# Weighing the values in two halves of 256 columns inside an attention loop on one NeuronCore

## The chip, the cores and the metric

The kernel runs on one core of one Trainium2 chip. The metric is the device time of one launch in microseconds (us), the median over runs. Engines are named as in the profile: PE is TensorE's matmuls, PEld its weight loads, ACT ScalarE, DVE VectorE, POOL GpSimd, SP the engine that issues most DMAs.

## The reference, cut to what matters

A post-norm transformer block in fp32: attention with a clipped relative position bias, a layer norm, a routed expert layer of single-head attentions, another norm. Only the attention is touched by the change. It has batch 4, 16 heads, length 2048 and head width 16, so 64 pairs of batch and head:

```python
qh = qh / math.sqrt(d)
scores = jnp.einsum('bhid,bhjd->bhij', qh, kh)
rel = jnp.clip(pos[None, :] - pos[:, None], -K, K) + K          # K = 64
bias_r = jnp.einsum('bhid,rd->bhir', qh, rel_pe)
bias = jnp.take_along_axis(bias_r, jnp.broadcast_to(rel[None, None], (b, h, l, l)), axis=-1)
attn = jax.nn.softmax(scores + bias, axis=-1)
out = jnp.einsum('bhij,bhjd->bhid', attn, vh)
```

## The kernel before

The attention handles one pair (batch, head) per step. A step has 16 tiles t of 128 positions, and each tile has four units u, each with up to 512 columns. Three pieces of work from neighbouring pairs are interleaved in one hand-written order for each engine.

Pass 1, pair s: for a tile of 128 queries, the scores against all 2048 keys go into two PSUM tiles of two banks, ps_a (units 0 and 1) and ps_b (units 2 and 3) (pass1_bank, lines 367 and 372). VectorE takes the maximum of ps_a (line 325) and of ps_b with the bias added, which also writes the two blocks near the diagonal to SBUF (line 331). Both PSUM tiles have a single buffer.

Pass 2, the pair before (for the first LAG = 3 tiles, the pair before that one): for a tile n of 128 keys, the transposed scores with all 2048 queries, with the maximum already subtracted through two extra rows, are computed in four units of 512 columns. Each goes into one bank of a ring of three (pass2_far, line 401; the two blocks near the diagonal are transposed from SBUF by pass2_win, line 416). ScalarE takes the exponential of each unit from the ring to SBUF (probs, line 263), which frees the bank. probs has two buffers of four units, for even and odd n.

The weighing (weigh, line 458) multiplies the exponentials of the tile before, four chunks of 512 queries, with V (16 columns and a column of ones). The four chunks use four column groups of the array, so they run side by side; in fp32 each is two matmul instructions, 8 in all. They accumulate in ps_acc over the 16 tiles of a pair. It comes after the second unit (u == 1) of each tile. After the last, ScalarE copies ps_acc out (line 284).

Odd and even pairs use rows 0 to 63 and rows 64 to 127 of the array. From tile LAG on, pass 1 of one pair and pass 2 of the other therefore use different halves of its rows; in tiles 0 to 2 both use the same half.

For the next pair, bias_pair (line 436) makes the bias products of two tiles after the last unit of each even tile, in a bank of the same ring; ScalarE copies them out (line 269), and SP writes them to DRAM and reads them back skewed. After tile 0, the maxima of the pair are turned (turn_shift, line 443), also through the ring, copied by ScalarE (lines 277, 278) and sent by DMA to two rows of the queries; GpSimd adds them to the stored blocks (line 232).

The order of the ring is a table (ring_places) from which both engines compute their semaphore counts: a unit's count in ring_used is its place in that order, and TensorE waits before each unit until the bank's last user was read. The weighing waits until the fourth unit of the tile before was read, and signals av_done, for which ScalarE waits before it writes the same buffer of probs two tiles later, and before it copies ps_acc. Steps 2 to 61 run in a hardware loop of four steps on every engine.

Of the kernel before, what the change touches and what calls it, by code (L numbers as in the profile page):

```python
# [19 lines left out]
NT = L // P  # L20
# [4 lines left out]
CH = 512  # L25
# [3 lines left out]
VW = D + 1  # L29
# [30 lines left out]
def attention(nc, q_parts, ka_parts, kb_parts, pe_parts, values, skew, heads_out, turns, x_rows):  # L60
# [4 lines left out]
    with ExitStack() as ctx:  # L65
# [8 lines left out]
        v_head = [sb(f"v_head{j}", [P, NT, VW], F32) for j in range(SLOTS)]  # L74
# [3 lines left out]
        probs = sb("probs", [P, 8, CH], F32)  # L78
# [11 lines left out]
        ps_acc = ps("ps_acc", [P, CH], F32)  # L90
# [11 lines left out]
        ring_used = sem("ring_used")  # L102
# [6 lines left out]
        av_done = sem("av_done")  # L109
# [143 lines left out]

        @block.scalar
        def _(act):
            def exps(s, t):
                n = (t - LAG) % NT
                r = s - 1 if t >= LAG else s - 2
                for u, c in enumerate(chunks(n)):
                    if u == 0 and not (isinstance(r, int) and r == 0 and n < 2):  # L260
                        act.wait_ge(av_done, NT * r + n - 1)
                    act.wait_ge(ring_ready, count(s, "exp", t, u))
                    act.activation(probs[:, 4 * (n % 2) + c, :], ps_ring[bank("exp", t, u)][:, :], ACT.Exp).then_inc(ring_used, 1)  # L263

            def keep_bias(s, t):
                act.wait_ge(ring_ready, count(s, "bias", t))
                if begins(s) >= 0:
                    act.wait_ge(skew_written, 16 * (NC * s + t // TC + 1))
                act.activation(bias_rows[:, t:t + 2, :], ps_ring[bank("bias", t)][:, :].rearrange("p (t r) -> p t r", t=2),  # L269
                               ACT.Copy).then_inc(ring_used, 1)  # L270

            def keep_shift(s):
                act.wait_ge(ring_ready, count(s, "shift"))
                if begins(s) > 1:
                    act.wait_ge(shift_loaded, 32 * (s - 1))
                out = ps_ring[bank("shift")][0:NT, 0:P]
                act.activation(shift_hi[:, :], out, ACT.Copy)
                act.activation(shift_all[:, :], out, ACT.Copy).then_inc(ring_used, 1)

            def keep_acc(s):  # L280
                act.wait_ge(av_done, NT * (s + 1))
                if begins(s) > 0:
                    act.wait_ge(acc_stored, 16 * NC * s)
                act.activation(acc[:, :], ps_acc[:, :], ACT.Copy).then_inc(acc_kept, 1)  # L284

            def step(s):
                for t in range(NT):
                    if has_exp(s, t):
                        exps(s, t)
                    if t == LAG and begins(s) > 1:  # L290
                        keep_acc(s - 2)
                    if t % 2 == 0 and has_pair(s, 1):
                        keep_bias(s, t)
                    if t == 0 and begins(s) > 0 and has_pair(s, -1):
                        keep_shift(s)

            act.wait_ge(const_done, 1)
            act.dma_start(skew[:, 0:P * RB].rearrange("t (p w) -> p t w", w=RB), s_win[:, 2:2 + NT, :]).then_inc(zero_done, 16)
            act.dma_start(skew[:, P * RB:SK_TILE].rearrange("t (p w) -> p t w", w=P + 1),
                          s_win[:, 2:2 + NT, 0:P + 1]).then_inc(zero_done, 16)  # L300
            for s in (-1, 0, 1):
                step(s)
            with act.Fori(0, LOOPS) as i:
                for k in range(SLOTS):
                    step(SLOTS * i + 2 + k)
            for s in range(NH - 2, NH + 2):
                step(s)
# [50 lines left out]
        def _(pe):  # L358
# [48 lines left out]
            def pass2_win(k, t, u, done):  # L407
                n = (t - LAG) % NT
                r = k - 1 if t >= LAG else k - 2
                c = chunks(n)[u]  # L410
                out, last = ps_ring[bank("exp", t, u)], None
                for q in range(c * TC, (c + 1) * TC):
                    if side(q, n) is None:
                        w = window_blocks(q).index(n)
                        at = (q - c * TC) * P
                        last = pe.transpose(out[:, at:at + P], s_win[:, 2 + NT * (r % 2) + q, w * P:(w + 1) * P], ident[:, :])  # L416
                if done:
                    last.then_inc(ring_ready, 1)
# [11 lines left out]
            def bias_pair(s, k, t):  # L430
                g, j = slot(k + 1)
                rows = rows_of(k + 1, KROWS)
                free_ring(s, "bias", t)
                out = ps_ring[bank("bias", t)]
                for h in range(2):
                    last = pe.matmul(out[:, h * RB:(h + 1) * RB], q_st[j][rows, (t + h) * P:(t + h + 1) * P], pe_st[rows, :],  # L436
                                     start=True, stop=True)
                last.then_inc(ring_ready, 1)
# [3 lines left out]
                free_ring(s, "shift")  # L442
                pe.transpose(ps_ring[bank("shift")][0:NT, 0:P], neg_max[:, :], ident[:, :]).then_inc(ring_ready, 1)

            def weigh(s, k, t, fill):

                n = (t - 1 - LAG) % NT
                r, kr = (s - 1, k - 1) if t > LAG else (s - 2, k - 2)
                if t == 0:
                    pe.wait_ge(ring_used, before(s))  # L450
                else:
                    pe.wait_ge(ring_used, count(s, "exp", t - 1, 3))
                if n == 0:
                    pe.wait_ge(v_loaded[kr % SLOTS], 16 * fill)
                    if not isinstance(r, int) or r > 0:
                        pe.wait_ge(acc_kept, r)
                for c in range(NC):
                    last = pe.matmul(ps_acc[32 * c:32 * c + VW, :], v_head[kr % SLOTS][:, n, :], probs[:, 4 * (n % 2) + c, :],  # L458
                                     start=n == 0, stop=n == NT - 1)
                last.then_inc(av_done, 1)  # L460

            def step(s, k, fills):

                if has_pair(s, 1):
                    pe.wait_ge(loaded[(k + 1) % SLOTS], 96 * fills[2])
                for t in range(NT):
                    for u in range(4):
                        if has_exp(s, t):
                            pass2_open(s, t, u)
                            win = has_win(t, u)  # L470
                            if win and u == 2:
                                pass2_win(k, t, u, False)
                            pass2_far(k, t, u, not (win and u == 1))
                        if has_pair(s, 0):
                            pass1_bank(s, k, t, u)
                        if u == 1:
                            if has_exp(s, t) and win:
                                pass2_win(k, t, u, True)
                            if has_weigh(s, t):
                                weigh(s, k, t, fills[0])  # L480
                    if t % 2 == 0 and has_pair(s, 1):
                        bias_pair(s, k, t)
                    if t == 0 and begins(s) > 0 and has_pair(s, -1):
                        turn_shift(s)

# [14 lines left out]
SLOTS = 4  # L500
# [3 lines left out]
def side(tile, n):  # L504

    return next((right for right, m in far_blocks(tile) if m == n), None)


def chunks(n):

    mid = list(dict.fromkeys(((n - 1) % NT // TC, n // TC)))
    rest = [c for c in range(NC) if c not in mid]
    if len(mid) == 1:
        mid.append(rest.pop())
    return [rest[0], *mid, rest[1]]


def begins(s):
    return s if isinstance(s, int) else 2


def has_pair(s, ahead):
    return not isinstance(s, int) or 0 <= s + ahead < NH


def has_exp(s, t):
    return has_pair(s, -1) if t >= LAG else has_pair(s, -2)


def has_weigh(s, t):  # L530
    return has_pair(s, -1) if t > LAG else has_pair(s, -2)


def ring_places():


    units = []
    for t in range(NT):
        units += [("exp", t, u) for u in range(4)]
        units += [("bias", t)] if t % 2 == 0 else []  # L540
        units += [("shift",)] if t == 0 else []
    return {unit: (at + (at > 5) + (at > 40)) % 3 for at, unit in enumerate(units)}

# [4 lines left out]
def bank(*unit):  # L548
    return RING[unit]
# [8 lines left out]
def before(s):  # L558

    if isinstance(s, int):  # L560
        return sum(len(in_step(k)) for k in range(-1, s))
    return before(2) + len(RING) * (s - 2)


def count(s, *unit):

    return before(s) + in_step(s).index(unit) + 1
# [1141 lines left out]
```

## Time and profile before

| | |
|---|---|
| median of 3 runs | 4938.15 us (4910.52 to 4951.98) |
| the profiled execution | 4928.0 us |
| its span, first to last instruction | 4926.3 us |
| granted TensorE clock, mean of the span | 0.858 |
| PE busy | 4168.3 us (85%) |
| ACT busy | 2803.1 us (57%) |
| DVE busy | 2936.9 us (60%) |

The span is the time of the program on the profiled core; busy is the union of an engine's instructions. The granted clock is a share of the full 2.4 GHz: 1.00 in a stretch is full speed, 0.50 is 1.2 GHz, a value between is a mixture over time. Matmuls are pipelined, so their durations overlap; what a step of TensorE costs is read from start to start. In the timeline, rows in square brackets show the idle time before an instruction and what ended it; rows of like instructions in sequence are merged (x8).

### The profile page before, as it was taken

Reading aid. Unit: us, or ns where it says so; the run is one execution under the profiler, and the core shown is the slowest. Engines: PE = TensorE matmul, PEld = TensorE weight load, DVE = VectorE, ACT = ScalarE, POOL = GpSimd, SP = SyncE. Lnnn points to the kernel's source line nnn. Section 1 sums busy time; section 2 is a strip of 40 time slices with the busy share of each in tenths; the row PEclk is TensorE's granted clock in tenths of the full one; section 3 lists DMA queues with packets and bytes.
Section 4 is the critical chain, followed back from the end, with each engine's and each line's share of the span. In section 5 each row is a group of like instructions: output and inputs, shape, how many; then the busy total and the mean of one; then the engine's idle time right before and its main releaser. Section 6 shows DMA issues by size and latency. Waiting matters only on the chain. (4 is left out here: it accounts for less than half of the span.)

```text
span 4926.3 us, 80624 instructions
## 1 busy us (share of the span) xinstructions
PE 4168.3 (85%) x25116; PEld 2097.5 (43%) x25116; DVE 2936.9 (60%) x4411; ACT 2803.1 (57%) x5420; POOL 799.2 (16%) x693
## 2 busy tenths in 40 slices
PE   7516999999999999999999999999999999673684
PEld 4313444444444444444444444444444444263463
DVE  3225766666666666657666666666666666166544
ACT  4312766666666666667666666666666666410253
POOL 0000111111111111111111111111111111031574
PEclk9765998988998898979898989898989898885797
DMA  6666333333433333333333333333434341171255
GB/s 203 202 194 157 101 101 93 93 93 93 100 96 96 92 97 93 98 91 100 89 104 89 97 95 99 93 93 93 101 90 101 93 103 59 34 269 58 80 134 131
DMA packets 412761, 529.34 MB, mean 107 GB/s; under 512 B 27904, under 2 KB 368528, under 8 KB 401040
## 3 DMA queue, kind: packets, MB, share of 16 engines
q1 hardware_dynamic: 377968, 482.72, 36.3%
q0 software_dynamic: 13312, 20.98, 2.3%
q10 hardware_dynamic: 21024, 19.93, 1.3%
q8 instruction: 240, 3.93, 0.3%
q14 instruction: 217, 1.78, 0.1%
HBM read 281.46 MB, written 245.21 MB: 107 GB/s over the span
## 5 line engine op out<-in xcount | busy, mean ns | idle before, releaser
L263 ACT ACTIVATE a_probs<-a_ps_ring 128x512 f32<-128x512 f32 x4096 | 2271.6, 600 | 1302.1 <-PE a_ps_ring L401 1166.9
L331 DVE CUSTOM_DVE_ANT_1 a_s_win<-a_ps_b,a_bias_win 128x1024 f32<-128x1024 f32 x960 | 1175.8, 1225 | 1060.1 <-PE a_ps_b L372 1059.7
L325 DVE TENSOR_REDUCE a_maxima<-a_ps_a 128x1 f32<-128x1024 f32 x1024 | 1251.8, 1222 | 225.7 <-PE a_ps_a L372 124.4
L458 PE MATMUL a_ps_acc<-a_probs,a_v_head 128*17 128x512 f32 x8192 | 1209.5, 665 | 8.8 <-ACT a_acc L284 7.8
L232 POOL TENSOR_TENSOR a_s_win<-a_s_win,a_neg_max 128x1024 f32<-128x1024 f32 (+2 forms) x320 | 487.6, 1545 | 3245.1 <-DVE a_neg_max L340 3245.1
L401 PE MATMUL a_ps_ring<-a_q_st,a_kb 50*128 50x512 f32 (+3 forms) x2048 | 857.8, 434 | 165.1 <-ACT a_probs L263 69.7
L401 PE MATMUL a_ps_ring<-a_q_st,a_ka 50*128 50x512 f32 (+3 forms) x2304 | 910.2, 447 | 65.8 <-ACT a_probs L263 37.9
L401 PEld LDWEIGHTS a_ps_ring<-a_q_st,a_ka 50*128 50x128 f32 x2304 | 412.5, 199 | 747.6 <-ACT a_probs L263 611.2
L372 PE MATMUL a_ps_a<-a_ka,a_q_st 48*128 48x512 f32 (+3 forms) x1664 | 708.7, 450 | 10.6 <-DVE a_maxima L325 10.3
L401 PEld LDWEIGHTS a_ps_ring<-a_q_st,a_kb 50*128 50x128 f32 x2048 | 410.9, 201 | 614.2 <-ACT a_probs L263 354.6
L372 PE MATMUL a_ps_b<-a_kb,a_q_st 48*128 48x256 f32 (+3 forms) x1664 | 614.7, 380 | 0.9 <-DVE a_maxima L331 0.7
L416 PE MATMUL a_ps_ring<-a_ident,a_s_win 128*128 128x128 f32 x2048 | 542.0, 328 | 0.0
L416 PEld LDWEIGHTS a_ps_ring<-a_ident,a_s_win 128*128 128x128 f32 x2048 | 237.4, 148 | 490.4 <-issue 273.8
L269 ACT ACTIVATE a_bias_rows<-a_ps_ring 128x512 f32<-128x512 f32 x512 | 307.8, 601 | 161.2 <-PE a_ps_ring L436 149.7
L372 PEld LDWEIGHTS a_ps_b<-a_kb,a_q_st 48*128 48x128 f32 x1664 | 349.8, 210 | 26.1 <-DVE a_maxima L331 6.4
L436 PE MATMUL a_ps_ring<-a_pe_st,a_q_st 48*128 48x256 f32 x1024 | 245.5, 323 | 124.5 <-DMA a_kb<-between_kb_parts 93.2
L372 PEld LDWEIGHTS a_ps_a<-a_ka,a_q_st 48*128 48x128 f32 x1664 | 322.5, 197 | 14.5 <-DVE a_maxima L325 14.3
L372 PE MATMUL a_ps_a<-a_kb,a_q_st 48*128 48x512 f32 (+3 forms) x768 | 317.3, 426 | 0.5 <-DMA a_kb<-between_kb_parts 0.5
L367 PE MATMUL a_ps_b<-a_ka,a_q_st 48*128 48x256 f32 x1024 | 308.8, 302 | 0.0
L436 PEld LDWEIGHTS a_ps_ring<-a_pe_st,a_q_st 48*128 48x128 f32 x1024 | 193.8, 207 | 164.2 <-issue 93.5
L372 PE MATMUL a_ps_b<-a_ka,a_q_st 48*128 48x512 f32 (+3 forms) x640 | 245.0, 395 | 2.4 <-DVE a_maxima L331 2.4
L458 PEld LDWEIGHTS a_ps_acc<-a_probs,a_v_head 128*17 128x17 f32 x8192 | 140.2, 97 | 192.4 <-issue 148.1
(203 smaller groups left out, 2934.9 us busy)
## 6 DMA issues: line engine op xcount, KB each, us to landing
between_skew<-a_bias_rows SPq DMA_DIRECT2D x256, 512.0 KB, 5.6
a_bias_win<-between_skew SPq DMA_DIRECT2D x128, 512.0 KB, 3.8
a_bias_win<-between_skew SPq DMA_DIRECT2D x128, 384.0 KB, 3.6
a_ka<-between_ka_parts SPq DMA_DIRECT2D x64, 272.0 KB
between_q_parts<-p_parts SPq DMA_DIRECT2D x32, 512.0 KB
between_kb_parts<-p_parts SPq DMA_DIRECT2D x32, 512.0 KB
a_q_st<-between_q_parts SPq DMA_DIRECT2D x64, 256.0 KB
a_kb<-between_kb_parts SPq DMA_DIRECT2D x64, 256.0 KB
```

The costliest lines, as they stand in the source:

```text
L232: pool.tensor_tensor(tiles, tiles, shift, ALU.add).then_inc(win_shifted, 1)
L263: act.activation(probs[:, 4 * (n % 2) + c, :], ps_ring[bank("exp", t, u)][:, :], ACT.Exp).then_inc(ring_used, 1)
L269: act.activation(bias_rows[:, t:t + 2, :], ps_ring[bank("bias", t)][:, :].rearrange("p (t r) -> p t r", t=2), ACT.Copy).then_inc(ring_used, 1)
L325: dve.tensor_reduce(maxima[buf][:, t, 0:1], ps_a[:, :], AX.X, ALU.max).then_inc(max_a, 1)
L331: dve.tensor_tensor_reduce(out=kept, in0=ps_b[:, :].rearrange("p (a w) -> p a w", a=2), in1=bias_win[:, 0:t + 2:t + 1, :], scale=1.0, scal ...
L367: last = pe.matmul(out[:, CH:CH + RB], lhs, ka[j][rows, t * P:t * P + RB], start=True, stop=True)
L372: last = pe.matmul(out[:, col:col + many * P], lhs, src[rows, n * P:(n + many) * P], start=True, stop=True)
L401: last = pe.matmul(out[:, at * P:to * P], src[rows, n * P:(n + 1) * P], q_st[j][rows, (q0 + at) * P:(q0 + to) * P], start=True, stop=True)
L416: last = pe.transpose(out[:, at:at + P], s_win[:, 2 + NT * (r % 2) + q, w * P:(w + 1) * P], ident[:, :])
L436: last = pe.matmul(out[:, h * RB:(h + 1) * RB], q_st[j][rows, (t + h) * P:(t + h + 1) * P], pe_st[rows, :], start=True, stop=True)
L458: last = pe.matmul(ps_acc[32 * c:32 * c + VW, :], v_head[kr % SLOTS][:, n, :], probs[:, 4 * (n % 2) + c, :], start=n == 0, stop=n == NT - 1)
```

## The change

The weighing of a tile is made in two halves. Each of the four chunks is cut in columns 0 to 255 and 256 to 511; the first half comes after unit 1, the second after unit 3. Each half is 8 matmul instructions of 256 columns. The waits stand before the first half, the signal after the second; only the very first matmul of a pair clears the accumulator's flags. The bias products of even tiles move from after unit 3 to after unit 1, ahead of the first half of the weighing; ScalarE's copy of them moves to between the second and third exponential, and the ring's order follows. The copy of ps_acc stands after the fourth exponential as before.

```diff
-            def exps(s, t):
+            def exps(s, t, units):
...
-                for u, c in enumerate(chunks(n)):
+                for u in units:
+                    c = chunks(n)[u]
...
                     if has_exp(s, t):
-                        exps(s, t)
+                        exps(s, t, (0, 1))
+                    if t % 2 == 0 and has_pair(s, 1):
+                        keep_bias(s, t)
+                    if has_exp(s, t):
+                        exps(s, t, (2, 3))
                     if t == LAG and begins(s) > 1:
                         keep_acc(s - 2)
-                    if t % 2 == 0 and has_pair(s, 1):
-                        keep_bias(s, t)
...
-            def weigh(s, k, t, fill):
+            def weigh(s, k, t, half, fill):
...
+                cols = slice(half * CH // 2, (half + 1) * CH // 2)
+                if half == 0:
+                    pe.wait_ge(ring_used, before(s) if t == 0 else count(s, "exp", t - 1, 3))
+                if half == 0 and n == 0:
...
                 for c in range(NC):
-                    last = pe.matmul(ps_acc[32 * c:32 * c + VW, :], v_head[kr % SLOTS][:, n, :], probs[:, 4 * (n % 2) + c, :],
-                                     start=n == 0, stop=n == NT - 1)
-                last.then_inc(av_done, 1)
+                    last = pe.matmul(ps_acc[32 * c:32 * c + VW, cols], v_head[kr % SLOTS][:, n, :], probs[:, 4 * (n % 2) + c, cols],
+                                     start=n == 0 and half == 0, stop=n == NT - 1 and half == 1)
+                if half == 1:
+                    last.then_inc(av_done, 1)
...
-                        if u == 1:
-                            if has_exp(s, t) and win:
-                                pass2_win(k, t, u, True)
-                            if has_weigh(s, t):
-                                weigh(s, k, t, fills[0])
-                    if t % 2 == 0 and has_pair(s, 1):
-                        bias_pair(s, k, t)
+                        if has_exp(s, t) and win and u == 1:
+                            pass2_win(k, t, u, True)
+                        if u == 1 and t % 2 == 0 and has_pair(s, 1):
+                            bias_pair(s, k, t)
+                        if u % 2 and has_weigh(s, t):
+                            weigh(s, k, t, u // 2, fills[0])
...
-        units += [("exp", t, u) for u in range(4)]
+        units += [("exp", t, u) for u in range(2)]
         units += [("bias", t)] if t % 2 == 0 else []
+        units += [("exp", t, u) for u in range(2, 4)]
         units += [("shift",)] if t == 0 else []
```

## Rows read from the trace of the kernel before

**Rows 1.** The page's 40 slices: TensorE's granted clock in tenths of full speed.
```profile
PEclk9765998988998898979898989898989898885797
```

**Rows 2.** Stretches (length, busy of PE PEld DVE ACT POOL, clock, DMA); turns of the shift.
```profile
492.00:4280.00 3788.00, 3533.07 (x21152) 1656.21 (x21150) 2422.61 (x3059) 2493.21 (x4749) 506.07 (x378) 0.89 0.37 92
2298.00:2352.00 54.00, 50.65 (x337) 24.04 (x335) 38.81 (x49) 38.92 (x76) 7.97 (x7) 1.00 0.42 105
2352.00:2376.00 24.00, 23.18 (x95) 11.12 (x94) 10.89 (x14) 12.17 (x25) 6.63 (x5) 0.57 0.41 80
2376.00:2412.00 36.00, 32.71 (x223) 14.77 (x223) 26.48 (x32) 25.87 (x49) 0.00 (x0) 1.00 0.34 102
...
L443 PE MATMUL a_ps_ring<-a_ident,a_neg_max x64: 269/277/384, 443.1 to 4214.8; 128*16 128x128 f32 x64
...
2298.15 0.28 PE L443 MATMUL a_ps_ring<-a_ident,a_neg_max 128*16 128x128 f32 x1
...
2352.24 0.28 PE L443 MATMUL a_ps_ring<-a_ident,a_neg_max 128*16 128x128 f32 x1
```

**Rows 3.** Timeline (start us, us, engine line op): a pair's first tiles; the loop's end.
```profile
2353.21 0.50 PE L401 MATMUL a_ps_ring<-a_q_st,a_kb 50*128 50x512 f32 x1 [0.70 <-ACT a_bias_rows L269]
...
2355.40 1.91 PE L458 MATMUL a_ps_acc<-a_probs,a_v_head 128*17 128x512 f32 x8
...
2361.36 1.91 PE L458 MATMUL a_ps_acc<-a_probs,a_v_head 128*17 128x512 f32 x8
...
2414.14 0.49 PE L401 MATMUL a_ps_ring<-a_q_st,a_kb 50*128 50x512 f32 x1 [3.40 <-issue]
```

**Rows 4.** Timeline at full clock: an even tile, an odd tile, a step without a wait.
```profile
2399.98 0.50 PE L401 MATMUL a_ps_ring<-a_q_st,a_ka 50*128 50x512 f32 x1
...
2403.45 0.50 PE L401 MATMUL a_ps_ring<-a_q_st,a_ka 50*128 50x512 f32 x1
...
2403.79 0.40 PE L401 MATMUL a_ps_ring<-a_q_st,a_kb 50*128 50x512 f32 x1
...
2403.99 2.15 ACT L263 ACTIVATE a_probs<-a_ps_ring 128x512 f32<-128x512 f32 x4 [0.82 <-PE a_ps_ring L401]
2404.03 0.39 PE L401 MATMUL a_ps_ring<-a_q_st,a_kb 50*128 50x512 f32 x1
...
2405.06 0.44 PE L416 MATMUL a_ps_ring<-a_ident,a_s_win 128*128 128x128 f32 x2
...
2405.43 1.05 PE L458 MATMUL a_ps_acc<-a_probs,a_v_head 128*17 128x512 f32 x8
...
2406.41 0.49 PE L401 MATMUL a_ps_ring<-a_q_st,a_ka 50*128 50x512 f32 x1
...
2475.97 0.39 PE L372 MATMUL a_ps_a<-a_kb,a_q_st 48*128 48x512 f32 x1
...
2476.29 0.44 PE L416 MATMUL a_ps_ring<-a_ident,a_s_win 128*128 128x128 f32 x2
```

**Rows 5.** Timeline at 1.2 GHz: tiles after the third of a pair.
```profile
2366.66 1.91 PE L458 MATMUL a_ps_acc<-a_probs,a_v_head 128*17 128x512 f32 x8
...
2369.39 0.62 PE L401 MATMUL a_ps_ring<-a_q_st,a_ka 50*128 50x512 f32 x1
...
2369.82 0.62 PE L401 MATMUL a_ps_ring<-a_q_st,a_ka 50*128 50x512 f32 x1
...
2370.35 0.72 PE L372 MATMUL a_ps_a<-a_kb,a_q_st 48*128 48x512 f32 x1
2371.00 0.69 PE L416 MATMUL a_ps_ring<-a_ident,a_s_win 128*128 128x128 f32 x2
2371.62 1.91 PE L458 MATMUL a_ps_acc<-a_probs,a_v_head 128*17 128x512 f32 x8
2373.46 0.79 PE L401 MATMUL a_ps_ring<-a_q_st,a_ka 50*128 50x512 f32 x1
...
2374.05 0.53 PE L401 MATMUL a_ps_ring<-a_q_st,a_ka 50*128 50x512 f32 x1
```

More of the change, by code:

```diff
@@ L443, in turn_shift @@
                 pe.transpose(ps_ring[bank("shift")][0:NT, 0:P], neg_max[:, :], ident[:, :]).then_inc(ring_ready, 1)
-            def weigh(s, k, t, fill):
+            def weigh(s, k, t, half, fill):
                 n = (t - 1 - LAG) % NT
                 r, kr = (s - 1, k - 1) if t > LAG else (s - 2, k - 2)
[L449 to L453, printed above, removed]
+                cols = slice(half * CH // 2, (half + 1) * CH // 2)
+                if half == 0:
+                    pe.wait_ge(ring_used, before(s) if t == 0 else count(s, "exp", t - 1, 3))
+                if half == 0 and n == 0:
                     pe.wait_ge(v_loaded[kr % SLOTS], 16 * fill)
```

## The prediction

> **What bounds the kernel now.** I read the page's slices first: in the middle ones, which are the attention, the granted clock wavers between 8 and 9 tenths and falls to 7 [rows 1]. Then I asked for stretches [rows 2]. From 492 to 4280 us TensorE is busy for 3533 of 3788 us (93%), VectorE for 2423, ScalarE for 2493, and the mean clock is 0.89. TensorE is the bound, and it has two speeds. One pair of 16 tiles, from 2298.15 to 2352.24 (two turns of the shift, line 443), takes 54.0 us with the clock at 1.00, all of it. The 64 turns lie between 443.1 and 4214.8 us, which gives 3771.7 / 63 = 59.9 us for a pair on average. So an average pair loses 5.9 us against a full-clock pair. Of that, the loop of four pairs ends with 3.40 us in which TensorE does nothing [rows 3], 0.85 us a pair. The other 5.05 us are the lower clock.
>
> Where does it fall, and what does a tile cost there? From 2352 to 2376 us the mean clock is 0.57, then 1.00 again [rows 2]. The fall comes around the start of a pair: after the shift is turned, TensorE waits 0.70 us for ScalarE [rows 3]; the loop's 3.40 us pause is the other place. At 1.2 GHz the weighings start at 2355.40, 2361.36, 2366.66 and 2371.62 [rows 3, 5]: tiles of 5.96, 5.30 and 4.96 us, mean 5.41, with TensorE busy 23.18 of the 24 us [rows 2]. A full-clock tile takes 54.0 / 16 = 3.375. The difference is 2.03 us, so 5.05 / 2.03 = 2.5 tiles of 16 run at the lower clock.
>
> At full clock the timeline [rows 4] shows two kinds of tile. An odd tile (2403.45 to 2406.41) takes 2.96, an even one with the bias products (2399.98 to 2403.45) takes 3.47. While the unbroken weighing runs (2405.43 to 2406.41, 0.98 us), ScalarE empties the ring and then idles 0.82 us; after it TensorE runs ahead and waits for ScalarE to empty a bank. Neither is full: each waits for the other by turns.
>
> **What the change costs and saves.** Steps of TensorE from start to start, full clock [rows 4]: third unit 0.34 (2403.45 to 2403.79), fourth 0.24 (to 2404.03), first 0.24 taken as the fourth, second with the change to the transposes 0.32 (2475.97 to 2476.29, where nothing is waited for), transposes 0.37 (2405.06 to 2405.43), weighing 0.98: 2.49 us of work in an odd tile of 2.96, so 0.47 is wait. An even tile has 0.24 more work (the two 256-column products, as many columns as a unit): 2.73 of 3.47.
>
> *Added, full clock.* The 8 matmuls of a weighing become 16 of half the columns, with 8 more weight loads of 17 columns. The weighing takes 0.98 us at 2.4 GHz and 1.84 at 1.2 (2371.62 to 2373.46) [rows 4, 5]; if only the streaming part doubles, that part is 0.86 and 0.12 is a fixed tail, so the second half costs another 0.12. The second half stands between score products, another shape of the array: the step ahead of it takes 0.32 instead of 0.24 (+0.08), the unit after it 0.34 instead of 0.24 (+0.10). Sum 0.30 a tile. The bias products go from between two units of their own shape to between the transposes and the weighing: +0.10 and +0.08 on even tiles.
>
> The Trainium skill (TensorEngine Tiling (Array Packing), Key Properties) says that a change of tiling mode drains the engine. By that rule the change, which adds two changes of shape to each tile and two more to even ones, is pure cost to TensorE; the trace agrees with some 0.1 us for each side, which is what the sum already has.
>
> *Saved, full clock.* ScalarE needs 2.15 us for four exponentials [rows 4] and 0.60 for the bias copy. TensorE would need 2.49 + 0.30 = 2.79 on odd tiles and 2.73 + 0.48 = 3.21 on even ones, both above ScalarE's 2.15 and 2.75, and no bank is asked for before its reader is done, since half a weighing now stands between each two units. VectorE is busy for 38.81 us of a full-clock pair [rows 2], 2.43 a tile, also less. So the waits go and TensorE's work is the tile: 2.96 to 2.79 and 3.47 to 3.21, 8 of each a pair: 3.4 us off 54.0. Of the 0.70 us at the turn of the shift I take off 0.4, as the second half now lies ahead of the turn. A full-clock pair: 50.2 us, or 3.14 a tile. If no wait went, it would be 54.0 + 8 x 0.30 + 8 x 0.48 = 60.2; nothing in the rows keeps the waits, so I take 50.2.
>
> *At the lower clock there is no wait to save.* The step ahead of the transposes takes 0.65 (2370.35 to 2371.00) against 0.43 for a plain one (2369.39 to 2369.82): +0.22. The unit after a weighing takes 0.59 (2373.46 to 2374.05): +0.16. With the tail 0.12 that is 0.50 a tile, and 0.38 more on even tiles, 0.19 on average [rows 5]. A tile goes from 5.41 to 6.10 us, 2.96 above a full-clock one.
>
> *At nothing:* the last accumulator copy (ScalarE, after the fourth unit of tile 3) now waits for the second half, but TensorE wants it only after two more units; if that cover went, 0.60 us once a pair. The write of a tile's bias rows on SP's queue is released by the copy, now half a tile earlier; the reads and loads behind it keep their order. POOL's shift waits for ring counts at the turn, which come no later than the turn itself. The semaphore for the weighing comes at the fourth unit, ahead of the first unit of the next tile, which ScalarE waits for anyway.
>
> **What decides is how many tiles run at the lower clock.** With n of 16, a pair takes 50.2 + 0.85 + 2.96 n. Break-even with 59.9 is n = 3.0. Two things pull apart. Falls should be fewer: the 0.70 us wait shrinks and half a weighing fills the turn, so mainly the pause at the loop's end is left, one pair in four. But rises should be much rarer. The rows show the clock back not in the 5.96 us tile, nor in the 5.30, but after the 4.96 one [rows 2, 3, 5], at the point where TensorE had worked through an unbroken 1.84 us of weighing. Changed tiles at this clock take 5.5 us at best (4.96 + 0.50), their weighing comes in pieces of 0.98 us, and drains stand between. They look like the tiles in which the clock stayed low. The ends are n = 1 (rises as before, falls only at the loop) and n = 16 (no rise). Since the changed tile is nearest to the rows in which it stayed low, I take a stay of about 20 tiles after each loop pause: n = 5 on average.
>
> **Sum.** A pair: 50.2 + 0.85 + 14.8 = 65.9, 5.95 more than 59.9; times 64 is +381. Profiled execution 4928 us, its span 4926.3; the median of the runs is 4938.15, 10 above. 4926 + 381 = 5307, say 5310.
>
> **Rivals.**
> 1. *The clock stays low for most of the loop.* n = 8: 74.7 us, +949, about 5880. n = 16: +2466, about 7390. For: no changed tile is as short as the one after which it rose. Against: the score products of both halves of the array still overlap after tile 3.
> 2. *The clock pattern stays* (n = 2.5): 58.5 a pair, -93, about 4835; n = 3 gives the old time.
> 3. *The clock falls less and rises as before* (n = 1): 54.0 a pair, -377, about 4550. It decides for faster as soon as n is under 3.0. For: TensorE's waits, and one of the two places of the fall, go. Against: the stretches at half clock show TensorE busy throughout, so absence of waits did not lift it.
> The Trainium skill (TensorE: Matmul & The Clock Gate, Part 1) says that activity releases the clock and idleness throttles it. By its plain reading rival 3 holds; the trace agrees on the fall after idle time but shows half clock at 23.18 busy of 24 us.
> 4. *Waits stay at full clock* (60.2 us a pair, or 3.76 a tile, n = 2.5): 60.2 + 0.85 + 2.5 x 2.34 = 66.9, +448, about 5370. Against: the waits of [rows 4] are ScalarE's, which has less work than TensorE.
>
> **Chances.** Forecast, n between 3.2 and 6.5: 0.38. Rival 1: 0.23. Rival 2: 0.12, split between faster and about even. Rival 3: 0.23. Rival 4: 0.04. About 1% is what can be told from no change. Faster 0.27, within 1% 0.08, slower 0.65. The range reaches from close to rival 3 to beyond n = 8: 4600 to 6300.
>
> **What would show it.** Line 458 with 16384 matmuls of 256 columns. Full-clock tiles of about 2.8 and 3.2 us, ScalarE's idle time before its exponentials split in small parts; a full-clock pair near 50 us. Low-clock tiles near 6 us. A mean clock of 0.8 or less over the attention, falls chiefly at the loop's end, each with a long stay. I am wrong if the mean clock is 0.89 or higher, or if full-clock tiles don't shorten.

## The result, and the profile after

| | before | changed |
|---|---|---|
| median of 4 runs | 4939.31 us (4910.52 to 4951.98) | 5309.77 us (5246.73 to 5418.51) |
| span of the profiled execution | 4926.3 us | 5416.8 us |
| granted clock, mean of the span | 0.858 | 0.74 |
| PE busy | 4168.3 us | 4877.0 us (90%) |
| ACT busy | 2803.1 us | 2937.1 us (54%) |
| DVE busy | 2936.9 us | 2935.6 us (54%) |

The changed kernel takes 1.068 times as long (95% interval 1.057 to 1.079). That ratio goes by the two shorter runs of the changed kernel, since a run over 1.5% above the fastest of its kernel is set apart as slow; by the medians it is 1.075. Its four runs scatter over 172 us, those of before over 41; the profiled one is the longest of the four, which has to do with the clock, as will be seen. So the readings below are by the pair and the tile.

The granted clock in 40 slices, from the page of the changed kernel (against [rows 1]):

```profile
PEclk9755598897979597887789657557859555776697
```

And the weighing's group, from its costliest groups of instructions:

```profile
L460 PE MATMUL a_ps_acc<-a_probs,a_v_head 128*17 128x256 f32 x16384 | 1616.5, 474 | 0.4 <-ACT a_probs L264 0.4
```

Single slices now stand at 5 tenths, which is 1.2 GHz from end to end. The stretches of the changed kernel (length, busy us and instructions of PE, PEld, DVE, ACT, POOL, granted clock, DMA share, GB/s; against [rows 2]):

```profile
492.00:4777.00 4285.00, 4239.41 (x29360) 2069.62 (x29356) 2425.39 (x3063) 2633.91 (x4759) 506.45 (x380) 0.74 0.33 82
704.40:756.70 52.30, 52.30 (x468) 26.74 (x464) 38.40 (x50) 40.76 (x75) 8.04 (x6) 1.00 0.42 108
541.10:631.50 90.40, 90.40 (x467) 42.31 (x463) 39.49 (x50) 42.59 (x75) 8.03 (x6) 0.50 0.25 63
...
4200.00:4670.00 470.00, 470.00 (x2398) 220.86 (x2397) 204.72 (x254) 219.95 (x388) 45.73 (x34) 0.50 0.22 58
```

Its turns of the shift, one group for the whole span (count, first and last times, form):

```profile
L446 PE MATMUL a_ps_ring<-a_ident,a_neg_max x64: 276/278/385, 442.7 to 4711.9; 128*16 128x128 f32 x64
```

A pair at full clock takes 52.3 us instead of 54.0: the change makes the kernel faster there, and TensorE is busy for all of it. A pair wholly at 1.2 GHz takes 90.4 us, also with TensorE busy for all of it. The mean pair is (4711.9 - 442.7) / 63 = 67.8 us, 7.9 more than the 59.9 before. With a mean clock of 0.74, 2 x 0.26 x 4285 = 2230 us of that stretch run at 1.2 GHz; at 90.4 / 16 = 5.65 us a tile these are 394 of 1024 tiles, 6.2 of 16. One stay alone lasts past the 470 us of the last stretch.

The timeline of the changed kernel at full clock, an odd and an even tile (against [rows 4]):

```profile
769.93 0.49 PE L404 MATMUL a_ps_ring<-a_q_st,a_ka 50*128 50x512 f32 x1
...
770.26 0.39 PE L404 MATMUL a_ps_ring<-a_q_st,a_ka 50*128 50x512 f32 x1
...
770.59 0.63 PE L460 MATMUL a_ps_acc<-a_probs,a_v_head 128*17 128x256 f32 x8
...
771.15 0.50 PE L404 MATMUL a_ps_ring<-a_q_st,a_ka 50*128 50x512 f32 x1
...
772.78 0.50 PE L404 MATMUL a_ps_ring<-a_q_st,a_ka 50*128 50x512 f32 x1
...
773.32 2.41 ACT L264 ACTIVATE a_probs<-a_ps_ring 128x512 f32<-128x512 f32 x4 [0.39 <-PE a_ps_ring L404]
...
776.01 0.50 PE L404 MATMUL a_ps_ring<-a_q_st,a_ka 50*128 50x512 f32 x1
```

The odd tile takes 772.78 - 769.93 = 2.85 us (2.96 before), the even one 776.01 - 772.78 = 3.23 (3.47 before). No row of TensorE has a wait, and ScalarE waits 0.39 us at a time instead of 0.82. Half a weighing, 0.56 us, stands where TensorE used to run ahead of ScalarE.

Now the two places at which the clock fell before (against [rows 3]), the turn of the shift and the end of the loop, in the changed kernel:

```profile
756.70 0.28 PE L446 MATMUL a_ps_ring<-a_ident,a_neg_max 128*16 128x128 f32 x1
756.91 0.50 PE L404 MATMUL a_ps_ring<-a_q_st,a_kb 50*128 50x512 f32 x1
...
1273.47 0.49 PE L404 MATMUL a_ps_ring<-a_q_st,a_kb 50*128 50x512 f32 x1 [2.41 <-issue]
...
1275.90 1.06 PE L460 MATMUL a_ps_acc<-a_probs,a_v_head 128*17 128x256 f32 x8
```

The stretch behind it:

```profile
1280.00:1336.00 56.00, 56.00 (x288) 26.98 (x291) 23.72 (x31) 26.53 (x48) 5.57 (x4) 0.50 0.30 69
```

At the turn there is no wait left (0.70 us before). At the end of the loop TensorE still does nothing for 2.41 us, and directly behind it the half weighing takes 1.06 us instead of 0.63, the mark of 1.2 GHz, which then lasts for these 56 us. Call the time from a fall of the clock to its next rise a stay. In the trace's record of the granted clock, from 492 us to the last turn, the kernel before falls 37 times: 23 times within 3.0 us behind a turn and 14 times in or just behind the pause at the loop's end. Its median stay is 20 us, its longest 58. The changed kernel falls 15 times, 13 of them at the loop's end and 2 behind a turn; its median stay is 65 us, its longest 481. One more stay, which begins at 288 us, ahead of the loop, ends at 473 us before and at 680 us in the changed kernel.

Last, tiles at 1.2 GHz (against [rows 5]):

```profile
563.90 0.79 PE L404 MATMUL a_ps_ring<-a_q_st,a_ka 50*128 50x512 f32 x1
...
564.49 0.63 PE L404 MATMUL a_ps_ring<-a_q_st,a_ka 50*128 50x512 f32 x1
...
565.05 1.06 PE L460 MATMUL a_ps_acc<-a_probs,a_v_head 128*17 128x256 f32 x8
...
566.04 0.79 PE L404 MATMUL a_ps_ring<-a_q_st,a_ka 50*128 50x512 f32 x1
...
566.63 0.31 PE L404 MATMUL a_ps_ring<-a_q_st,a_kb 50*128 50x128 f32 x1
...
568.90 0.79 PE L404 MATMUL a_ps_ring<-a_q_st,a_ka 50*128 50x512 f32 x1
...
574.51 0.79 PE L404 MATMUL a_ps_ring<-a_q_st,a_ka 50*128 50x512 f32 x1
```

The odd tile takes 5.00 us, the even one 5.61. A half weighing takes 0.99 us (565.05 to 566.04), two of them 1.98 against 1.84 whole; the unit behind it 0.59 against 0.43; the step ahead of it 0.56 against 0.43.

### The profile page after: what moved, and what is told of

The parts are those of the page before. It is cut to its first block and busy times, and to the rows that moved or that the text cites. A ratio compares the mean times of both kernels' runs of the same rounds, so it can differ in the third digit from the quotient of the medians.

```text
span 5416.8 us, 97009 instructions
## 1 busy us (share of the span) xinstructions
PE 4877.0 (90%) x33308; PEld 2511.7 (46%) x33308; DVE 2935.6 (54%) x4411; ACT 2937.1 (54%) x5420; POOL 799.4 (15%) x693
## 5 line engine op out<-in xcount | busy, mean ns | idle before, releaser
L264 ACT ACTIVATE a_probs<-a_ps_ring 128x512 f32<-128x512 f32 x4096 | 2324.7, 596 | 1571.4 <-PE a_ps_ring L404 1267.3
L460 PE MATMUL a_ps_acc<-a_probs,a_v_head 128*17 128x256 f32 x16384 | 1616.5, 474 | 0.4 <-ACT a_probs L264 0.4
L404 PE MATMUL a_ps_ring<-a_q_st,a_ka 50*128 50x512 f32 (+3 forms) x2304 | 1031.2, 504 | 19.1 <-DMA a_q_st<-a_shift_lo 19.1
L404 PE MATMUL a_ps_ring<-a_q_st,a_kb 50*128 50x512 f32 (+3 forms) x2048 | 914.9, 480 | 32.1 <-issue 31.6
L404 PEld LDWEIGHTS a_ps_ring<-a_q_st,a_ka 50*128 50x128 f32 x2304 | 475.4, 233 | 604.2 <-ACT a_probs L264 395.0
L375 PE MATMUL a_ps_b<-a_kb,a_q_st 48*128 48x256 f32 (+3 forms) x1664 | 695.8, 424 | 0.9 <-DVE a_maxima L334 0.8
L419 PE MATMUL a_ps_ring<-a_ident,a_s_win 128*128 128x128 f32 x2048 | 605.3, 363 | 0.0
L460 PEld LDWEIGHTS a_ps_acc<-a_probs,a_v_head 128*17 128x17 f32 x16384 | 289.0, 101 | 358.3 <-issue 140.6
L375 PEld LDWEIGHTS a_ps_b<-a_kb,a_q_st 48*128 48x128 f32 x1664 | 402.1, 242 | 49.4 <-DVE a_maxima L334 6.3
L439 PE MATMUL a_ps_ring<-a_pe_st,a_q_st 48*128 48x256 f32 x1024 | 316.5, 397 | 99.0 <-DMA a_kb<-between_kb_parts 95.4
```

Source lines behind the costliest of these rows:

```text
L375: last = pe.matmul(out[:, col:col + many * P], lhs, src[rows, n * P:(n + many) * P], start=True, stop=True)
L404: last = pe.matmul(out[:, at * P:to * P], src[rows, n * P:(n + 1) * P], q_st[j][rows, (q0 + at) * P:(q0 + to) * P], start=True, stop=True)
L460: last = pe.matmul(ps_acc[32 * c:32 * c + VW, cols], v_head[kr % SLOTS][:, n, :], probs[:, 4 * (n % 2) + c, cols], start=n == 0 and half = ...
```

## The experiments

The theory: the low clock begins where TensorE is idle, 0.70 us at the turn or 3.40 us at the loop's end; it ends more rarely once the weighing is cut in two pieces with other work and drains between; so the change has fewer falls and longer stays. The experiments ask which part of the change does what, and whether the pause is the cause. All ratios are to the kernel before on the same chip.

### Which part lengthens the stays

**Halves only.** The weighing as changed, the bias products, their copy and the ring's order as before.

```diff
-                        if u == 1 and t % 2 == 0 and has_pair(s, 1):
-                            bias_pair(s, k, t)
                         if u % 2 and has_weigh(s, t):
                             weigh(s, k, t, u // 2, fills[0])
+                    if t % 2 == 0 and has_pair(s, 1):
+                        bias_pair(s, k, t)
```

> Only the weighing is split; the bias products, their copy and the ring's order stand as in the kernel before. My theory (at 1.2 GHz the pieces of the weighing, with drains between, keep the clock from rising): falls chiefly at the loop's pause, long stays, a mean clock under 0.80 and 5150 to 5350 us. Rival A (the moved bias products are what lengthens the stays): about 4940 us with stays of some 20 us as before. A full-clock pair: between 52 and 54 us, since ScalarE's bias copy comes late again.

Measured: 6289.62 us (6220.97 to 6318.96), ratio 1.271 (1.260 to 1.282). The side was right, the size not: this is the slowest kernel of the study, and rival A's 4940 us is out. Two stretches of this kernel:

```profile
492.00:5612.00 5120.00, 5060.76 (x28866) 2404.64 (x28870) 2457.98 (x3057) 2587.47 (x4671) 499.01 (x374) 0.56 0.27 68
...
670.00:1860.00 1190.00, 1179.27 (x6262) 553.77 (x6263) 534.21 (x662) 563.35 (x1013) 104.39 (x78) 0.50 0.26 66
```

Its timeline at the turn of the shift:

```profile
512.31 0.28 PE L444 MATMUL a_ps_ring<-a_ident,a_neg_max 128*16 128x128 f32 x1
513.18 0.50 PE L402 MATMUL a_ps_ring<-a_q_st,a_kb 50*128 50x512 f32 x1 [0.59 <-ACT a_bias_rows L270]
...
516.60 1.05 PE L458 MATMUL a_ps_acc<-a_probs,a_v_head 128*17 128x256 f32 x8
```

The wait at the turn is still there (0.59 us, for the bias copy), and at 516.60 the half weighing takes 1.05 us: the clock has fallen. Of its 16 falls 12 come at the turn. One stay covers the 1190 us of the second stretch, some 13 pairs, and the median stay is 157 us. So the cut weighing makes the stays long, and the moved bias products were what saved the changed kernel from the falls at the turn. I had not separated the two when I expected 5150 to 5350.

**Bias products only.** The changed kernel with the weighing whole (`cols = slice(0, CH)`), after the second unit.

> Only the bias products move (with their copy and place in the ring); the weighing is whole, 8 matmuls of 512 columns after the second unit. My theory: stays of some 20 us as before, mean clock near 0.86, 4900 to 5000 us. Rival A (the moved bias products lengthen the stays): 5250 to 5350 us.

Measured: 5071.39 us (4958.28 to 5121.27), no interval; mean clock 0.84 from 492 to 4344 us. A little above my band, far below rival A's. 39 falls, 25 at the turn, 14 at the loop's end, median stay 31 us. At this turn TensorE waits only 0.25 us, and the clock falls all the same. The parts need each other: neither alone keeps the clock up at the turn.

**Both halves together.** The 16 matmuls of 256 columns one behind the other.

```diff
-                        if u % 2 and has_weigh(s, t):
-                            weigh(s, k, t, u // 2, fills[0])
+                        if u == 1 and has_weigh(s, t):
+                            weigh(s, k, t, 0, fills[0])
+                            weigh(s, k, t, 1, fills[0])
```

> The changed kernel with both halves of the weighing one behind the other after the second unit: the same 16 matmuls of 256 columns and the same weight loads, but no score products between them, so two changes of shape a tile fewer. My theory: the clock behaves as before, 4920 to 5030 us. Rival B (more and smaller matmuls and weight loads are the cost, wherever they stand): 5250 to 5350 us.

Measured: 5026.97 us (4987.73 to 5122.86), ratio 1.020 (1.012 to 1.027), at the upper end of my band; rival B's 5250 us is out. 31 falls, 17 of them at the turn, median stay 31 us again, the longest 109 us:

```profile
492.00:4272.00 3780.00, 3603.53 (x28882) 1958.81 (x28880) 2391.55 (x3059) 2471.42 (x4673) 498.26 (x373) 0.86 0.37 93
```

The same instructions and the same weight loads, and the stays of hundreds of microseconds are gone. What lengthens them is the place of the second half, between score products, not the number of matmuls.

### Is the pause the cause of the falls

**The changed kernel without the loop.** The four pairs of the loop written out for all 60 steps on each engine.

```diff
-            with pe.Fori(0, LOOPS) as i:
-                for k in range(2, 2 + SLOTS):
-                    step(SLOTS * i + k, k, [i + (k + d) // SLOTS + 1 for d in (-1, 0, 1)])
-            for s in range(NH - 2, NH + 2):
+            for s in range(2, NH + 2):
                 step(s, s, [(s + d) // SLOTS + 1 for d in (-1, 0, 1)])
```

> The changed kernel with the hardware loop of four pairs written out on every engine, so that the pause of TensorE at each loop end (2.3 to 2.6 us in the changed kernel) should go. My theory: after the first stay no event lowers the clock any more, nearly every pair takes the 52.3 us of a full-clock pair of the changed kernel, and the whole comes to 4550 us (4450 to 4700), below the kernel before. Rival C (the pieces of the weighing lower the clock by themselves, the pause only happens to stand there): falls at any place, 5200 to 5400 us. Rival D (code written out must be fetched while it runs, and TensorE stalls for it): over 5400 us with idle time all along.

Measured: 4485.18 us (4458.51 to 4503.29), ratio 0.910 (0.904 to 0.917), within my band. One row says it:

```profile
492.00:3764.00 3272.00, 3272.00 (x28942) 1670.90 (x28942) 2407.51 (x3065) 2515.37 (x4681) 499.14 (x374) 1.00 0.42 107
```

TensorE is busy for 3272.00 of 3272.00 us, and after 524 us the clock doesn't fall once before the last turn. The pairs take 52.2 us each. Rivals C and D fall: in 62 turns the cut weighing does not once lower the clock by itself, and TensorE doesn't stall for code that runs straight on. The same change, 7% slower in the loop, is 9% faster than the kernel before without it.

**The kernel before without the loop.** The same edit on the kernel before.

> The kernel before with the hardware loop written out. My theory: the falls at the loop's end go, those at the turn of the shift (where TensorE waits 0.70 us for ScalarE's bias copy) remain, about one pair in two with stays near 24 us; about 4835 us (4750 to 4900). Rival F (all that the written-out loop gives is the absence of pauses, so it gives the kernel before what it gave the changed one, 9%): about 4490 us.

Measured: 4857.89 us (4835.1 to 4870.8), ratio 0.985 (0.976 to 0.993), near my 4835. Its 40 falls are all at the turn. Rival F falls: the written-out loop alone gives 1.5%, and the gain needs the changed order, which has no idle time at the turn. Like against like, both without the loop, the change makes the kernel about 8% faster (0.910 / 0.985 = 0.924).

**The changed kernel without the loop, halves only.**

> Only the weighing split, bias products as before, loop written out. My theory: here the clock falls at the turn of the shift (0.59 us wait behind the bias copy), so no pause is needed and the time stays near that of the same kernel with its loop, 5900 to 6300 us. Rival G (without pauses the clock stays up, as in the changed kernel written out): about 4500 us.

Measured: 5668.38 us in two runs (5574.88 and 5761.88), below my band of 5900 to 6300 but far above rival G. All 30 falls are at the turn, median stay 106 us. A full-clock pair of this kernel:

```profile
2344.20:2395.50 51.30, 50.82 (x464) 26.28 (x463) 39.09 (x50) 40.15 (x75) 8.04 (x6) 1.00 0.45 115
```

51.3 us: at full clock it beats the changed kernel's 52.2. Moving the eight bias products costs 0.9 us a pair there, net of the 0.48 us that this kernel waits at the turn.

**Pauses put back by hand.** ScalarE makes ten idle copies in 15 of the pairs, and TensorE waits for them.

```diff
+                    if t == 12 and s % 4 == 1 and s > 4:
...
+                        for i in range(10):
+                            last = act.activation(scratch[:, i, :], ident[:, :], ACT.Copy)
+                        last.then_inc(paused, 1)
...
+                    if t == 13 and s % 4 == 1 and s > 4:
+                        pe.wait_ge(paused, s // 4)
```

> The changed kernel with its loop written out (4485 us) and a pause put back by hand: in 15 of the pairs (5, 9, ... 61) ScalarE makes ten idle copies of 128x128 after tile 12 (about 2.5 us) and TensorE waits for the last of them before tile 13. My theory: each pause lowers the clock and it stays low for 30 to 400 us, 5100 to 5500 us in all. Rival E (something else in the written-out code, not the missing pause, held the clock up): about 4485 + 15 x 2.5 = 4525 us.

Measured: 5599.73 us (4750.34 to 6218.73), above my band of 5100 to 5500, and the four runs spread over 1468 us. The timeline of TensorE at the first pause:

```profile
719.68 0.62 PE L464 MATMUL a_ps_acc<-a_probs,a_v_head 128*17 128x256 f32 x8
...
721.35 0.47 PE L408 MATMUL a_ps_ring<-a_q_st,a_kb 50*128 50x512 f32 x1 [1.04 <-ACT a_bias_rows L270]
...
723.85 1.05 PE L464 MATMUL a_ps_acc<-a_probs,a_v_head 128*17 128x256 f32 x8
```

And the longest stretch at the lower clock:

```profile
2150.00:5150.00 3000.00, 3000.00 (x15351) 1405.28 (x15352) 1309.43 (x1626) 1425.84 (x2566) 267.37 (x200) 0.50 0.24 62
```

TensorE's idle time was only 1.04 us, not the 2.5 I had planned, since it ran ahead of ScalarE by some work. Still the half weighing at 723.85 takes 1.05 us. Seven pauses met the full clock, with 1.04 us of idle time each; the clock fell behind five of them, within 2.4 us, and held at two. The eight that met the low clock gave TensorE no idle time to see. The last fall, behind the pause at 2124 us, lasted until the end of the attention: 3000 us at 1.2 GHz with TensorE busy for every one of them. The pauses cost 1115 us at the median, where rival E has the whole at 4525. A pause is enough to start a stay, though not each time.

### Making the stays short, or the falls none

**Whole weighing in the pair behind the pause.** `whole = k % SLOTS == 2 or begins(s) < 2` chooses the unbroken weighing in the first pair of each loop and in the first steps.

> The changed kernel with its loop, but in the first pair of each four (the one behind the loop's pause) and in the first steps the weighing is whole again, after the second unit; the bias products stay where the change has them. My theory: the falls stay, one a loop, but the clock rises again within the first pair (stays near 25 us instead of 24 to 481), the other three pairs take 52.3 us: 4650 us (4550 to 4800). Rival B (smaller matmuls in the other three pairs cost as such): above 5100 us.

Measured: 4925.18 us (4844.31 to 5016.63), missing my 4550 to 4800 but 385 us below the changed kernel. That is the time of the kernel before on its chip (4924.1). It still falls 14 times at the loop's end and twice at a turn; the median stay is 41 us, not 25, and single stays last 126 and 174 us. In these two the clock did not rise within the first pair, and the next pairs have the cut weighing. So the whole weighing shortens the stays, but doesn't make sure of a rise. The three other pairs take 52.3 us, so rival B falls again.

**Only tile 0's bias products moved, no loop.**

```diff
-                        if u == 1 and t % 2 == 0 and has_pair(s, 1):
+                        if u == 1 and t == 0 and has_pair(s, 1):
                             bias_pair(s, k, t)
...
+                    if t % 2 == 0 and t > 0 and has_pair(s, 1):
+                        bias_pair(s, k, t)
```

> Loop written out, weighing in halves, and of the bias products only those of tile 0, ahead of the turn of the shift, after the second unit; those of tiles 2, 4, ... 14 after the fourth, as before the change. My theory: the one moved product takes the wait away from the turn, which keeps the clock up there; the other seven moves only cost two more changes of shape each. So no fall after the first stay, a pair of about 51.4 us, 4430 us (4400 to 4470). Rival H (all eight moves are needed to keep the clock): falls at the turns as with the halves only, above 5400 us.

Measured: 4404.33 us (4362.83 to 4654.53), ratio 0.887 (0.879 to 0.894). The pairs take 50.8 us. Rival H falls: one of the eight moves holds the clock at 53 of the 55 turns that meet it high. But not with certainty: its profiled execution, the 4654 us one, has two falls near a turn (at 3063 and 3790 us), with no idle time of TensorE over 0.1 us near them. The same holds for the changed kernel's two falls behind a turn. What let the clock fall there is open.

**The same, with the weighing whole in steps -1 to 1.**

> The kernel of e10_bias_of_tile0_moved with the weighing whole in the steps before the second, so that the first low stay ends sooner. My theory: the stay that began near 288 us ends near 490 instead of 524 us, worth 10 to 20 us: 4415 us. Rival: nothing, since the stay ends only where the score products of two pairs overlap.

Measured: 4373.73 us (4371.31 to 4380.47), ratio 0.884 (0.879 to 0.889): the lowest median of this study, 570 us below the kernel before on the same chip, and below the 4415 that I expected.

```profile
492.00:3662.00 3170.00, 3168.56 (x28816) 1634.87 (x28815) 2437.10 (x3056) 2499.72 (x4670) 499.20 (x374) 1.00 0.44 110
```

The first stay ends at 473 us, and the clock holds from there to the last turn. The four runs lie within 9 us, against 172 for the changed kernel: where no stay is left after 492 us, the scatter is small. That the whole weighing at the start gained anything is not shown: the two shortest runs of the kernel without it, 4363 and 4370 us, are as short, and the two intervals overlap.

### All falls together

From each profiled execution, 492 us to the last turn: how many turns met the clock at 2.4 GHz and how many of these were followed by a fall within some 4 us, the same for the loop's ends (or pauses by hand), and the stays.

| kernel | TensorE idle at the turn, us | falls / turns met | falls / loop's ends met | median and longest stay, us |
|---|---|---|---|---|
| before | 0.70 | 23 / 51 | 14 / 14 | 20, 58 |
| bias products only | 0.25 | 25 / 47 | 14 / 14 | 31, 109 |
| halves together | 0.25 | 17 / 47 | 14 / 14 | 31, 109 |
| halves only | 0.59 | 12 / 13 | 4 / 4 | 157, 1205 |
| changed | none | 2 / 33 | 13 / 13 | 65, 481 |
| before, no loop | 0.62 | 40 / 62 | | 20, 38 |
| halves only, no loop | 0.48 | 30 / 34 | | 106, 379 |
| changed, no loop | none | 0 / 62 | | |
| the same, pauses by hand | none | 0 / 24 | 5 / 7 | 160, 3052 |
| whole weighing behind the pause | none to 0.25 | 2 / 46 | 14 / 14 | 41, 174 |
| tile 0's bias products moved, no loop | none | 2 / 55 | | 154 and 280 |
| the same, whole weighing at the start | none | 0 / 62 | | |

Every loop's end that met the full clock lowered it. At the turn, a wait goes with falls and its absence nearly ends them, but the length of the wait alone doesn't decide: 0.25 us was followed by a fall in 25 of 47 cases, and 0.70 us was not in 28 of 51. At waits of 0.48 to 0.70 us the cut weighing makes falls likelier as well, 42 of 47 against 63 of 113. What decides beside the wait is open.

## Why the prediction was right, and where it was not

**The forecast, slower by stays that last longer.** 5310 us was forecast and 5309.77 measured, but the closeness is luck: errors cancel, and the range was 4600 to 6300. So each step by itself:

- *Which falls remain.* Right. The falls at the turn went (23 of 51 turns to 2 of 33), those at the loop's end stayed (14 of 14, 13 of 13). The 0.70 us wait went wholly, where I had taken off 0.4.
- *Rises get rarer since the weighing comes in pieces.* Right as a mechanism, and separated by the three experiments on the parts: halves together, median stay 31 us; halves apart, 65 to 157. Why a place between score products has this effect is argued from the drains, not shown.
- *How long.* n = 5 tiles of 16 was a choice between 1 and 16, and lucky; the profiled execution has 6.2. The median run is 109 us shorter, 1.7 a pair, which at 2.38 us a tile makes about 5.5. Of the 6.2, half a tile belongs to the stay that began at 288 us and lasts to 680 (188 us of it behind 492 us). The forecast put that stay at nothing more than before.
- *The full-clock tile.* Right in its parts: 2.79 and 3.21 forecast, 2.85 and 3.23 measured; 0.33 for the step ahead of the second half, 0.56 for the half and 0.33 for the unit behind it are the steps of the sum.
- *The full-clock pair.* 50.2 forecast, 52.3 measured. The step that failed is "8 of each a pair": the saving was taken for all 16 tiles. In the first tiles of a pair the score products of both pieces use the same rows of the array, and in the kernel before no row of TensorE between 2481.34 and 2487.98 us has a wait, so there is none to save. The weighings of tiles 1 and 3 in the kernel before, and the first halves of tiles 1, 2 and 3 in the changed one:

```profile
2481.34 1.05 PE L458 MATMUL a_ps_acc<-a_probs,a_v_head 128*17 128x512 f32 x8
...
2487.98 0.62 PE L458 MATMUL a_ps_acc<-a_probs,a_v_head 128*17 128x512 f32 x4
```

```profile
758.59 0.63 PE L460 MATMUL a_ps_acc<-a_probs,a_v_head 128*17 128x256 f32 x8
...
762.66 0.63 PE L460 MATMUL a_ps_acc<-a_probs,a_v_head 128*17 128x256 f32 x8
...
765.88 0.63 PE L460 MATMUL a_ps_acc<-a_probs,a_v_head 128*17 128x256 f32 x8
```

  Two tiles take 6.64 us before (2481.34 to 2487.98) and 7.29 after (758.59 to 765.88): 0.65 more, where I had 0.43 less. That is 1.1 of the 2.1 us; the rest I have not traced step by step.
- *The low-clock tile.* 6.10 forecast, 5.65 measured. Both terms were too high. A pair of the kernel with the bias products only, unbroken weighings and all at 1.2 GHz, takes 86.06 us:

```profile
1503.54:1589.60 86.06, 85.80 (x336) 39.47 (x336) 38.45 (x49) 41.09 (x76) 8.04 (x6) 0.50 0.25 66
```

  So the cut costs (90.4 - 86.06) / 16 = 0.27 us a tile there, where I had 0.50. The eight moves cost what I had, by estimate: such a pair takes 87.9 us in the kernel with the halves only and no loop, which makes 2.5 us a pair or 0.16 a tile, against 0.19. That leaves 5.22 for the base (estimate: 86.06 / 16 - 0.16), where I had 5.41, the mean of the first three tiles behind the turn, which are dear ones. Of the steps, the one ahead of a change of shape costs 0.13 more than a plain one (0.56 against 0.43), not 0.22; the 0.65 us I read it from holds more than that step. The tail (1.98 - 1.84 = 0.14) and the unit behind (0.16) are as forecast. These three make 0.43, so the pair as a whole wins back some of it, and I have not found where.
- *The sum.* By measurement 52.3 + 0.6 of pause + 2.38 x 6.2 = 67.7 us a pair; by forecast 50.2 + 0.85 + 2.96 x 5 = 65.9. The clock's term is 14.8 in both, from a dearer tile and fewer of them in the forecast: two errors that cancel.

**Rival 1** (the clock low for most of the loop) is not what happened here, but it is what the halves alone do (6290 us) and what one fall did to the pauses experiment. With the halves alone both the chance of a fall at the turn (12 of 13 against 2 of 33) and the median stay (157 us against 65) are greater. **Rival 2** (pattern unchanged) and **rival 3** (clock higher) are out by the mean clock of 0.74. The "against" of rival 3 held: TensorE's stretches without a wait did not lift the clock. Where the time goes below rival 3's 4550 us, to 4485 without the loop, it is because the clock doesn't fall, not because it rises sooner. **Rival 4** (waits stay) is out by the timeline.

The Trainium skill (TensorE: Matmul & The Clock Gate, Part 1) has idleness throttle the clock and activity release it. The trace agrees with the first half: a pause put in by hand, 1.04 us of idle time, is followed by a fall in five of seven cases. For the second half the measurement decides: TensorE stands busy in the profile for 3000.00 of 3000.00 us, and the clock is not released in all of them.

## What to carry to other kernels

Price a reordering of TensorE's work twice, once at each clock, and then ask what it does to the falls and to the rises; each may be worth more than the steps themselves. Here one order of work is 7% slower with a pause of 2.4 us in every fourth pair and 9% faster without it. A loop's end on an engine that is otherwise never idle is such a pause. A widening scatter between runs (172 us here, 41 before, 9 where no stay was left) can be a sign that stays of changing length decide the time.

## What the runs showed that I had not expected

- A stay at 1.2 GHz need not end soon: 3000 us in the pauses experiment and 1190 us with the halves only, with TensorE busy for 3000.00 and 1179.27 us of them. What lets the clock rise is not shown here.
- Short idle times on TensorE were followed by falls: 1.04 us put in by hand (5 of 7, the first 2.4 us behind it), 0.48 us at the turn with the halves only and no loop (30 of 34), 0.25 us with the bias products only (25 of 47). And four falls, two in the changed kernel and two in the one with only tile 0's bias products moved, came behind a turn without a wait.
- Writing out 60 steps on five engines costs nothing that the profile shows: the pair takes 52.2 us against 52.3 in the loop.
- The changed order's pause at the loop's end is shorter than that of before, 2.41 us against 3.40, and it lowers the clock all the same, 13 times of 13.
